# A four-layer graph network: edge attributes laid out by channel, and one transfer for two blocks

### Which function is being tuned?

```python
# L0: softmax aggregation, by channel
m = x[src] + edge_attr_64
ex = exp(m - segment_max(m, dst)[dst]);  agg = segment_sum(m * ex / segment_sum(ex, dst)[dst], dst)
x0 = relu(agg @ W.T + b) + x
# L1: two graph convolutions with normalised degrees
# L2: gated messages
total = batchnorm(concat(x[dst], x[src], edge_attr_128) @ fc_w.T + fc_b)
gate, core = split(total, 2, axis=1)
x2 = softplus(x + batchnorm(segment_sum(sigmoid(gate) * softplus(core), dst)))
# L3, twice: mean, min and max aggregation
h = concat(x[src], edge_attr_16 @ We + be) @ Wpre + bpre
agg = concat(mean(h, dst), min(h, dst), max(h, dst))
out = concat(x, agg, agg * amp) @ Wpost + bpost;  x = relu(batchnorm(out @ Wlin + blin))
```

### What does the change do?

The host hands over the three attribute arrays with channels first, by blocks, so that the transposes on TensorE (`turn_features`) and the copies on ScalarE (`features`) are gone and the attributes enter one product of 512 columns. `runs`, `seed_d` and `total_d` are laid out by block in DRAM, and each kind of load and store is one DMA for two blocks (the zeroing of `seed_d` one for four). In the PNA passes the mask rows are loaded once to two partitions; TensorE spreads them over 128 partitions and ScalarE makes the three masks from PSUM. The positions that the end gathers read are turned into the new order once (`by_blocks`, not shown). The core of the diff:

```diff
-        attr_to = [attr[:, :, :].rearrange("p s n -> p (s n)")[:, u * P:(u + 1) * P] for u in range(U)]
-        feat_to = [work[:, u * P:(u + 1) * P] for u in range(U)]
-        pre_to = [expd[:, 0, :], expd[:, 1, :], obuf_f[:, 0:2 * BLK], obuf_f[:, 2 * BLK:4 * BLK]]
+        pre_to = [a.rearrange("p (h u n) -> p h u n", h=2, u=2) for a in (work[:, 4 * BLK:8 * BLK], obuf_f[:, 0:4 * BLK])]
...
-        feat_ps = [(pe_[:, 0, 0:P], ph[:, 0:P])[u % 2] for u in range(U)]
+        mask_ps = [(pe_[:, 0, :], ph[:, :])[u % 2] for u in range(U)]
...
+        pair = lambda i, u: bass.ds(i * (U // 2) + u // 2, 1)
+        half_of_pair = lambda u: slice((u % 2) * BLK, (u % 2) * BLK + BLK)
+        by_block = lambda a: a.rearrange("(b p m) c -> b p (m c)", p=P, m=2 * J)
+        two_blocks = lambda a, i, u: by_block(a)[bass.ds(blk(i, u), 2), :, :].rearrange("b p n -> p b n")
...
             def attr_load(p, i, u):
-                b = blk(i, u)
-                if p == MSG:
-                    s_col.done(sp, p, i, u, back=U)
-                    sp.dma_start(totals[:, u, :], total_d[bass.ds(b, 1), :, :].rearrange("a p n -> (a p) n")).then_inc(s_att.sems[u], 16)
-                if p not in (SOFT, STAT, *PNA):
+                if u % 2:
                     return
-                if p == SOFT:
-                    s_col.done(sp, p, i, u, back=2)
-                else:
-                    s_eT.done(sp, p, i, u, back=U if p in PNA else 2)
-                if p != MSG:
-                    sp.sem_inc(s_in_order, 1)
-                for h, e0 in ((0, 0), (1, BASE1)):
-                    rows = bass.ds(b * BLK + e0, BLK)
-                    if p == SOFT:
-                        to = attr[:, u % 2, 0:2 * J * F].rearrange("p (j h c) -> p j h c", j=J, h=2)[:, :, h, :]
-                        of = ea64[rows, :].rearrange("(p j) c -> p j c", j=J)
-                    elif p == STAT:
-                        to = attr[:, u % 2, h * J * P:(h + 1) * J * P]
-                        of = ea128[rows, :].rearrange("(p j) c -> p (j c)", j=J)
-                    elif p in PNA:
-                        to = attr_to[u][:, h * F:h * F + F]
-                        of = ea16[rows, :].rearrange("(p j) c -> p (j c)", j=J)
-                    sp.dma_start(to, of).then_inc(s_att.sems[u], 16)
+                s_col.done(sp, p, i, u + 1, back=U)
+                v = u // 2
+                to, of = {SOFT: (attr[:, v, :], ea64), STAT: (edges_to[v], ea128), MSG: (totals[:, v, :], total_d),
+                          PNA1: (attr[v * F:v * F + F, 0, 0:BLK], ea16), PNA2: (attr[v * F:v * F + F, 0, 0:BLK], ea16)}[p]
+                sp.dma_start(to, of[pair(i, u), :, :].rearrange("a p n -> (a p) n")).then_inc(s_att.sems[u], 16)
 
             def seed_work(p, i, u):
 
-                b = blk(i, u)
-                if p == SOFT:
-                    for h in range(2):
-                        sp.dma_start(seed_d[bass.ds(b * BLK + h * H, BLK), :].rearrange("(p j) c -> p j c", j=J)
-                                     .rearrange("p (a j) c -> p a (j c)", a=2),
-                                     nothing[:, :].unsqueeze(1).broadcast_to([P, 2, 4 * F])).then_inc(s_zero_out, 16)
-                elif p == STAT:
-                    s_seT.done(sp, p, i, u, back=U)
-                    sp.sem_inc(s_in_order, 1)
-                    for h in range(2):
-                        sp.dma_start(seed[:, u, h, :, :].rearrange("p j c -> p (j c)"),
-                                     seed_d[bass.ds(b * BLK + h * H, BLK), :].rearrange("(p j) c -> p (j c)", j=J))\
-                          .then_inc(s_sed.sems[u], 16)
+                if p == SOFT and u == 0:
+                    rows = seed_d[bass.ds(i * (U * 2 * BLK), U * 2 * BLK), :].rearrange("(p m) c -> p (m c)", p=P)
+                    sp.dma_start(rows.rearrange("p (a n) -> p a n", n=4 * F),
+                                 nothing[:, :].unsqueeze(1).broadcast_to([P, U * 2 * BLK // P // 2, 4 * F])).then_inc(s_zero_out, 16)
+                elif p == STAT and u % 2 == 0:
+                    s_seT.done(sp, p, i, u + 1, back=U)
+                    to = arena[:, (U + u) * 2 * BLK:(U + u + 2) * 2 * BLK].rearrange("p (b n) -> p b n", b=2)
+                    sp.dma_start(to, two_blocks(seed_d, i, u)).then_inc(s_sed.sems[u], 16)
 
             def mask_load(p, i, u):
                 if u % 2:
                     return
                 s_res.done(sp, p, i, u, back=U - 1)
-                if p != MSG:
-                    sp.sem_inc(s_in_order, 1)
+                of = keep_d[:, bass.ds(blk(i, u) * BLK, 2 * BLK)]
                 if p == STAT:
-                    for h, to in enumerate((keep, neg)):
-                        sp.dma_start(to[:, u // 2, :],
-                                     keep_d[h:h + 1, bass.ds(blk(i, u) * BLK, 2 * BLK)].broadcast_to([P, 2 * BLK]))\
-                          .then_inc(s_kee.sems[u], 16)
+                    sp.dma_start(masks_of[:, 0:2, u // 2, :], of.unsqueeze(0).broadcast_to([P, 2, 2 * BLK])).then_inc(s_kee.sems[u], 16)
                     return
-                if p == MSG:
-                    sp.dma_start(keep[0:2, u // 2, :], keep_d[:, bass.ds(blk(i, u) * BLK, 2 * BLK)]).then_inc(s_kee.sems[u], 16)
+                if p != SOFT:
+                    sp.dma_start(keep[0:2, u // 2, :], of).then_inc(s_kee.sems[u], 16)
                     return
                 for h in range(2):
...
-            def turn_features(p, i, u):
-
-                if p not in (STAT, *PNA):
-                    return
-                s_att.done(pe, p, i, u)
-                s_eC.done(pe, p, i, u, back=1 if p == STAT else 2)
-                if p == STAT:
-                    for h in range(2):
-                        for j in range(J):
-                            last = nc.tensor.transpose(pe_[:, h, j:BLK:J], attr[:, u % 2, (h * J + j) * P:(h * J + j + 1) * P], ident[:, :])
-                else:
-                    last = nc.tensor.transpose(feat_ps[u], attr_to[u], ident[:, :])
-                last.then_inc(s_eT.sems[u], 1)
-
             def columns(p, i, u):
 
                 if p == MSG:
@@ -737,33 +698,32 @@
                 s = u % 2
                 s_gat.done(pe, p, i, u)
                 s_cus.done(pe, p, i, u, back=2)
-                if p == SOFT:
-                    s_att.done(pe, p, i, u)
-                if p in (STAT, *PNA):
-                    s_eC.done(pe, p, i, u)
+                s_att.done(pe, p, i, u - u % 2)
                 if p == STAT:
                     for h in range(2):
                         to = (pm[:, h, :], pt[:, 1 + h, :])[s]
-                        mm(to, weT[:, :], eT[:, s, h * BLK:(h + 1) * BLK], start=True, stop=False, skip_group_check=True)
+                        at = (u % 2) * 2 * BLK + h * BLK
+                        mm(to, weT[:, :], edges_to[u // 2][:, at:at + BLK], start=True, stop=False, skip_group_check=True)
                         for j in range(J):
                             last = mm(to[:, j:BLK:J], gat[:, u, j, h, :], ident[:, :],
                                       start=False, stop=True, skip_group_check=True)
                 else:
+                    to = pm[:, s, :]
+                    if p == SOFT:
+                        mm(to, ident[:, :], attr[:, u // 2, half_of_pair(u)], start=True, stop=False, skip_group_check=True)
+                    else:
+                        rows_of = slice(u * 32, u * 32 + 32)
+                        mm(to, wblk[rows_of, PNA.index(p), :], attr[rows_of, 0, 0:BLK], start=True, stop=False, skip_group_check=True)
                     for j in range(J):
-                        to = pm[:, s, j:BLK:J]
-                        if p == SOFT:
-                            mm(to, attr[:, u % 2, j * P:(j + 1) * P], ident[:, :], start=True, stop=False, skip_group_check=True)
-                        if p in PNA:
-                            mm(to, wblk[:, PNA.index(p), j, :], feat_to[u], start=True, stop=False, skip_group_check=True)
-                        last = mm(to, gat1[:, u, j * P:(j + 1) * P], ident[:, :],
-                                  start=(p in (GCN1, GCN2)), stop=True, skip_group_check=True)
+                        last = mm(to[:, j:BLK:J], gat1[:, u, j * P:(j + 1) * P], ident[:, :],
+                                  start=False, stop=True, skip_group_check=True)
                 last.then_inc(s_col.sems[u], 1)
...
-            def spread_mask(i, u):
-
-                s_kee.done(pe, MSG, i, u - u % 2)
-                s_res.done(pe, MSG, i, u, back=2)
-                mm(pm[:, u % 2, :], half_of[:, :], keep[0:2, u // 2, (u % 2) * BLK:(u % 2) * BLK + BLK],
+            def spread_mask(p, i, u):
+
+                s_kee.done(pe, p, i, u - u % 2)
+                s_res.done(pe, p, i, u, back=2)
+                mm(pm[:, u % 2, :] if p == MSG else mask_ps[u], half_of[:, :], keep[0:2, u // 2, half_of_pair(u)],
                    start=True, stop=True).then_inc(s_dec.sems[u], 1)
...
```

(140 more changed lines are left out.)

47 lines of the change are left out of this document (18 added, 29 removed).

### What does the profiler show before the change?

The page is one execution under the profiler, slowest core; times in us unless marked ns, Lnnn a source line. Parts: engine busy times, 40 slices in busy tenths (PEclk is TensorE's granted clock), DMA queues, the critical chain, the costliest instruction groups (busy, mean ns, idle before and its releaser), DMA issues.

```text
span 13195.7 us, 134647 instructions
## 1 busy us (share of the span) xinstructions
PE 6854.0 (52%) x40957; PEld 5461.8 (41%) x41055; DVE 5573.1 (42%) x7432; ACT 3200.9 (24%) x4968; POOL 6980.2 (53%) x7048
## 2 busy tenths in 40 slices
PE   4555555553777655555554442444444444444554
PEld 3333333332777533444433222444444344444443
DVE  3433333337873233343334884333333333333334
ACT  1222222221662000000001882222222212222221
POOL 4555555541431255555554554666666656666664
PEclk7666666665989877777777555666666666666666
DMA  5444444441436555555555662333333323333332
GB/s 121 132 131 132 131 131 132 132 132 53 165 157 256 218 170 173 182 182 178 178 178 165 202 202 67 105 105 105 102 103 106 104 72 108 102 103 106 105 105 74
DMA packets 1250593, 1784.04 MB, mean 135 GB/s; under 512 B 572789, under 2 KB 744570, under 8 KB 1240826
## 3 DMA queue, kind: packets, MB, share of 16 engines
q1 hardware_dynamic: 759943, 879.12, 20.5%
q10 hardware_dynamic: 275024, 617.80, 12.7%
q0 software_dynamic: 215456, 284.72, 10.1%
HBM read 921.34 MB, written 861.11 MB: 135 GB/s over the span
## 4 chain that ended last, share of the span: by engine, by line
another core or an unknown queue 43%; DVE 22%; issue 13%; PE 8%; ACT 6%; DMA 4%; POOL 2%; ACTq 1%; DVEq 1%; SPq 0%; POOLq 0%
DVE work L1434 13%; DMA arena<-near_d,dlo 2%; ACT arena L1113 2%; DMA feat<-adj_d 1%; DVE obuf L1875 1%; PE pn L926 1%; DVE feat L1459 1%; ACT arena L1090 1%; POOL sum_d L626 1%; PE pn L789 1%; ACTq L1096 1%; PE ph L926 1%; PE pe_ L798 1%; ACT obuf L1090 1%
## 5 line engine op out<-in xcount | busy, mean ns | idle before, releaser
L593 POOL DMA_INDIRECT arena<-table_d,idx_src x3136 | 2958.3, 943 | 1888.0 <-issue 888.1
L593 POOL DMA_INDIRECT arena<-in_x_dram,idx_src x1568 | 1490.6, 951 | 1470.1 <-DVE idx_src L1375 1020.1
L593 POOL DMA_INDIRECT arena<-tsrc_d,idx_src x1568 | 1479.2, 943 | 1102.0 <-DVE idx_src L1375 622.1
L1375 DVE TENSOR_SCALAR idx_src<-src_all 128x8 int32 (+1 forms) x784 | 160.0, 206 | 3755.8 <-remote 3605.5
L758 PE MATMUL pn<-ident,arena 128*128 128x128 f32 x4704 | 1208.4, 331 | 802.5 <-issue 799.2
L757 PE MATMUL pn<-work,wblk 128*128 128x128 f32 x3136 | 891.1, 351 | 1048.2 <-issue 1023.6
L758 PEld LDWEIGHTS pn<-ident,arena 128*128 128x128 f32 x4704 | 959.3, 243 | 919.2 <-issue 919.0
L1090 ACT ACTIVATE arena<-pn 128x512 f32<-128x512 f32 x1470 | 809.9, 595 | 1754.6 <-remote 1149.7
L1434 DVE TENSOR_TENSOR_SCAN work<-keep,work,pn 128x512 f32<-128x512 bf16 x588 | 752.7, 1280 | 1036.0 <-remote 940.8
L757 PEld LDWEIGHTS pn<-work,wblk 128*128 128x128 f32 x3136 | 706.1, 261 | 1103.1 <-issue 1081.3
L789 PE MATMUL pn<-ident,work 128*128 128x128 f32 x2352 | 565.3, 373 | 961.0 <-issue 514.7
(11 more groups left out here) (408 smaller groups left out, 13887.1 us busy)
## 6 DMA issues: line engine op xcount, KB each, us to landing
runs_d<-arena ACTq DMA_DIRECT2D x588, 768.0 KB
adj_d<-feat SPq DMA_DIRECT2D x37, 3136.0 KB
feat<-adj_d SPq DMA_DIRECT2D x37, 3136.0 KB
seed_d<-nothing SPq DMA_DIRECT2D x392, 256.0 KB
arena<-seed_d SPq DMA_DIRECT2D x392, 256.0 KB
attr<-in_edge_attr_dram SPq DMA_DIRECT2D x392, 256.0 KB
feat<-total_d SPq DMA_DIRECT2D x196, 512.0 KB
keep<-keep_d SPq DMA_DIRECT2D x588, 128.0 KB
```

Source lines behind the costliest of these rows:

```text
L593: g.indirect_dma_start(out=to, out_offset=None, in_=table, in_offset=bass.IndirectOffsetOnAxis(ap=idx, axis=0))\
```

### What were the times without the change?

| | |
|---|---|
| time, median of 3 runs | 10786.47 us (10779.37 to 10786.79) |
| span of the profiled execution | 13195.7 us |
| PE busy | 6854.0 us (52%), 40957 instructions |
| PE weight loads busy | 5461.8 us (41%), 41055 instructions |
| DVE busy | 5573.1 us (42%), 7432 instructions |
| ACT busy | 3200.9 us (24%), 4968 instructions |
| POOL busy | 6980.2 us (53%), 7048 instructions |
| DMA packets | 1250593, 1784.04 MB, of them 572789 under 512 B |
| mean granted TensorE clock | 0.690 |

### Did it help?

Change in run time: -0.27%.

The changed kernel takes 10753.56 us (median of 5 runs, 10737.52 to 10764.78), the kernel before 10786.69 us beside it. The ratio is 0.9973, 95% interval 0.9962 to 0.9984: 33 us faster, where 131 were forecast; the time lies inside the forecast range of 10500 to 10830, but the gain is a quarter of what was forecast.

What follows compares the result with a forecast made beforehand. GpSimd's row gathers were taken to bound the four gather passes. Of 170 us of waits about 0.6 would go, plus 30 us elsewhere, about 130 us in all: 10655 us, range 10500 to 10830.

Steps and rivals of the forecast that it cites:

- what bounds the kernel: Four gather passes: GpSimd's 6272 gathers set the pace, about 10 us per block, some 7800 us; the change removes none.
- unprofiled it loses only about 170 us there: Gather passes: the profiled span without GpSimd's waits is 10616 us, the timed kernel takes 10786, leaving about 170 us of waits.
- The 0.6 of it that was to be gained: Gather passes: shrinking TensorE stalls would recover about 0.6 of the 170 us of waits.
- 2580 us: Profiled span of 13195.7 us: GpSimd's waits, left after taking issue time, near 1880 us, out of all gather idle.
- TensorE's stops of 1.8 us between neighbouring products: Gather passes: TensorE stands still 1.8 us at a time while attribute loads are issued; these stalls were expected to shrink.
- some tens of us in the message pass and the pass ends: Outside GpSimd's waits in the gather passes: a further gain, put at 30 us in the sum.
- Mask spreading: Adds three ScalarE copies and one product per block, off the path of GpSimd.
- The bursts: Merged transfers of 0.5 to 2 MB delay gathers and instruction fetches: 0.3 us more per block, about 11000 us; slower 0.19.

### Why was the prediction wrong?

**The main cause.** The change relieves TensorE, ScalarE and the DMA queues, and in the four passes that gather node rows (SOFT, STAT, PNA1 and PNA2) none of them sets the time. GpSimd issues 6272 gathers 1.249 us apart and never waits inside such a pass, before the change as after it, in any execution as long as the timed ones. A ninth gather for each of the 784 blocks costs the kernel before 979.3 us, the full 784 times 1.249 us; and leaving out all but the first attribute loads changes its time from 10780.4 to 10782.3 us. What the change gained, 33 us, lies in the message pass, which has no gathers and became 40.7 us shorter. The Trainium skill, "DMA: Bandwidth & Descriptors", section "SWDGE vs HWDGE vs iDMA", says that descriptors of transfers issued from GpSimd are computed in software on its cores. The traces fit that: a gather holds GpSimd for 0.944 to 0.947 us in the median of every kernel, whatever else runs.

**Right: what bounds the kernel.** The prediction said that GpSimd's gathers bound the passes at about 10 us for a block, and that the change takes nothing from them. From first to last gather, STAT, PNA1 and PNA2 take 1956.4, 1956.1 and 1956.1 us in the changed kernel. In the kernel before, changed only so that the message pass loads the totals of two blocks in one transfer (its "paired totals", 10776.0 us), they take 1956.4, 1956.1 and 1956.0 us.

**The step that failed: "unprofiled it loses only about 170 us there".** A gather waits for VectorE's copy of its indices. The prediction took such waits out of the span of the profiled execution, found that 170 us less were left than the timed kernel takes, and read these 170 us as waits of the timed kernel. The measured term is 0, not 170: the ninth gathers found none to fill, and the kernel before with paired totals shows none inside a pass. The 0.6 of it that was to be gained, 102 us, is the whole miss: 10655 and 102 are 10757, and 10753.56 was measured.

Two things were wrong in the subtraction. Its 2580 us held 170.0 us of waits for the node tables between passes, which every run has (168.5 us after the change); with these left in, the same subtraction gives 10786 us, the timed value, and no wait is left over. And it took what remained of that execution to be as long as in a timed run. That the corrected sum comes out so closely is chance: by the table, the gather passes were lengthened by 2320 us and not by 2410, and the rest was 104 us longer, which nearly cancel. Here are the stages of three spans, from the first and last starts of gathers and of the message pass's scans:

| us | before, profiled | before with paired totals | changed |
|---|---|---|---|
| four gather passes, first to last gather | 10176.3 | 7856.5 | 7861.6 |
| message pass, first to last scan | 754.7 | 750.2 | 714.0 |
| all the rest | 2264.7 | 2161.1 | 2187.4 |
| span | 13195.7 | 10767.8 | 10763.0 |

The profiled execution of before was longer than the timed runs by 22%, by 2320 us in the gather passes and by 104 us elsewhere. The two other spans are within 0.1% of the median times of their kernels. The page before held the warning: 6272 gathers times 1.249 us are 7834 us, and with 754.7 and 2264.7 us for the rest, both from the slower execution, they make 10853 us, more than the 10786.5 us that were timed. There was no room left for a wait.

What befell that execution stays open. Its mean granted clock of TensorE was 0.690, while 42 timed runs of the same kernel show 0.767 to 0.773; that may be a result of TensorE's standing still as well as a cause. In the stretch from 9000 to 10400 us, in PNA1, its chain of waits gives the largest share to nothing that the profile names, where the changed kernel's (7000 to 8400 us) is gathers and their issue:

```profile
by line: another core or an unknown queue 65.8%; DVE work L1434 28.1%; issue 4.5%; DVE idx_src L1375 0.7%; DVEq L1375 0.6%; DVEq L1568 0.3%; DVEq L76 0.3%; DVEq L1524 0.2%
```

```profile
by line: POOL arena L568 73.5%; issue 26.0%; POOLq L562 0.4%; POOLq L648 0.3%
```

It was not the number of packets: with one kind of transfer changed and 1249026 packets against 1250593, the span was 10767.8 us. The prediction read TensorE's stops of 1.8 us between neighbouring products as a cost of the attribute loads; the kernel before with paired totals keeps those loads and the products, and TensorE waits there for gathered rows instead.

**Right in size, in part by luck: "some tens of us in the message pass and the pass ends".** 30 us were put there without a mechanism, and the kernel gained 33. The message pass is 40.7 us shorter in the traces; the pass ends did not gain (see below). In the pass, ScalarE waits for its own eviction (the copy of results out of PSUM), issues the store and only then goes on, and VectorE works beside GpSimd's affine step, which scales and shifts the loaded totals. Before (7240 to 7980 us), then changed (5615 to 6315 us): ScalarE's waits (us in total, times, longest us), then VectorE's products of two SBUF operands (busy, mean ns | idle before):

```profile
ACT arena L1119 <- ACT obuf L1090: 134.9, 189, 1.0
L1450 DVE TENSOR_TENSOR work<-arena 128x512 f32<-128x512 f32 x190 | 160.3, 843 | 62.1 <-ACT arena L1115 61.9
L1543 DVE TENSOR_TENSOR work<-work,arena 128x512 f32<-128x512 f32 x191 | 154.5, 809 | 22.9 <-DVE work L1434 9.9
```

```profile
ACT arena L1066 <- ACT obuf L1045: 65.4, 95, 0.7
L1393 DVE TENSOR_TENSOR work<-arena 128x512 f32<-128x512 f32 x190 | 132.1, 695 | 69.8 <-ACT arena L1062 69.8
L1486 DVE TENSOR_TENSOR work<-work,arena 128x512 f32<-128x512 f32 x191 | 133.1, 697 | 22.9 <-DVE work L1377 9.9
```

The largest part that runs show is the store: for two blocks at once ScalarE stops half as often. With that alone changed, the kernel before went from 10780.24 to 10757.29 us and its pass from 754.7 to 733.1 us. With a store for each block put back into the changed kernel, its pass went from 714.0 to 736.2 us, and the gain on the kernel before fell from 33 to 13 us (ratios 0.9973 and 0.9989, whose intervals overlap slightly).

The other 19 us of the pass come when the store is paired already, and paired totals are at least part of them. With them GpSimd's affine step, four operations at a time before as after, starts 3.2 us behind the start of a scan and not 2.1 us (medians), and the products are back to 0.70 us. Paired totals alone did that to the kernel before too, but shortened its pass by only 4 us, as VectorE then waited for ScalarE instead. Stores and totals do not make up all 40 us. The kernel before with paired totals and the changed kernel with a store for each block have the same of both, and their passes take 750.2 and 736.2 us. The issue of the store, 0.378 us in the old layout of `runs` and 0.338 us in the new one, would make 8 of these 14 us; for the other 6 us no cause is shown, and the kernel before with both parts was not run.

**Mask spreading** cost nothing, as said: TensorE and ScalarE have time to spare in PNA1 and PNA2, and both passes kept their length. (Its three copies per block on ScalarE are not all added: they replace two copies of twice the width for each two blocks.) **The bursts** of the merged transfers, named as the strongest way to a slower kernel, cost nothing in STAT, PNA1 and PNA2, and nothing that can be told in SOFT (1993.0 us, against 1988.0 to 1993.6 us in three variants of the kernel before).

**Left open:** the rest of the span, outside gathers and message pass, is 2187.4 us in the changed kernel, 2181.0 us with a ninth gather and 2163.2 us with a store for each block, and 2158.0 to 2167.4 us in four undisturbed variants of the kernel before. So up to 29 us of the 40.7 us may be given back there. One trace of each kernel does not show it firmly: the third of these kernels has the same code in those stages as the first. Nor do the times, as the interval of the gain reaches from 17 to 41 us.

### What carries over to other kernels?

Hold the span of a profiled execution against the timed runs before reading waits from it; where they differ by 22%, durations of single instructions can still be used, while waits and differences of long sums can't. Multiply the cadence of the engine that seems to bind by its count, add the stages without it, and compare with the time: if the sum reaches it, relieving other engines brings nothing in the stages that this engine binds. An extra copy of the binding instruction prices it in one run. A store that the pacing engine issues in its own loop is worth batching: here that saved 23 us for 196 blocks, though ScalarE waited for no transfer in that pass.

### What did the runs show of the hardware?

A gather of 128 rows costs the same 0.944 us and 0.30 us of issue for rows of 256 B (SOFT, PNA1, PNA2) and of 512 B (STAT). In SOFT a few run up to 2.1 us, and the mean is 0.967 us in the changed kernel.

VectorE and GpSimd slow each other in the message pass. In the first stretch, of the kernel before (timeline: start, us, instruction), a product that starts inside an affine operation takes 1.19 us instead of 0.69. In the second, of the changed kernel, the product keeps 0.71 us and the affine operation beside it takes longer:

```profile
7599.72 3.21 POOL L602 TENSOR_SCALAR arena<-feat,bnsc,bnbi 128x512 f32<-128x512 f32 x3
...
7602.28 1.19 DVE L1543 TENSOR_TENSOR work<-work,arena 128x512 f32<-128x512 f32 x1 [0.21 <-DVE work L1434]
...
7605.96 0.69 DVE L1543 TENSOR_TENSOR work<-work,arena 128x512 f32<-128x512 f32 x1
```

```profile
6000.23 5.01 POOL L577 TENSOR_SCALAR arena<-feat,bnsc,bnbi 128x512 f32<-128x512 f32 x4 [2.37 <-DMA feat<-total_d]
...
6002.22 0.71 DVE L1486 TENSOR_TENSOR work<-work,arena 128x512 f32<-128x512 f32 x1 [0.21 <-DVE work L1377]
...
6003.39 0.70 DVE L1393 TENSOR_TENSOR work<-arena 128x512 f32<-128x512 f32 x1 [0.46 <-ACT arena L1062]
```

From 7240 to 7980 us of the kernel before, 156 of 381 products took over 0.8 us. Each of them had started inside an affine operation and ended 0.53 to 0.54 us after it; of the products that started outside one, none was slowed. In the changed kernel it was 1 of 381 (5615 to 6315 us). There the affine operations pay: they took 0.77 us in the median before and 1.24 us after, with 1.81 us the longest in both.

The Trainium skill, "SBUF — State Buffer", section "SBUF: two separate sides", says that the two engines share one pair of ports under an exclusive lock, for a VectorE operation with two SBUF inputs against a GpSimd operation that reads SBUF, and that the one which starts first keeps it for its whole length. The first trace agrees: GpSimd's third operation ends at 7602.93, and the product that began at 7602.28 ends 0.54 us later. In the second trace the product wins although the affine operation starts 0.03 us before it (6002.19 and 6002.22), so the starts that the profile shows don't settle such close cases. Why the phase of paired transfers favours VectorE was not isolated.
